# Moving peaks, additions and splits between engines at the seam of two matrix products

## The edit

All eight peaks of W are taken on ScalarE (VectorE had the last one). The addition of tile 2 moves from GpSimd to VectorE, and GpSimd's additions 3 to 7 wait until b is split. On VectorE the peaks and the scale of W, the split of A and `sum_x1(7)` change places with their neighbours; `split_hct(0)` comes before `split_b`. On ScalarE `split_ar` goes ahead of `make_y(0)`, `split_w(0)` ahead of the first yT, `split_b` ahead of slice 3, and `gate_weight(t)` ahead of `make_y(t + 1)`. On TensorE the exchange of the W peaks moves from k = 2 to k = 0 of tile 7, the transposes of y of tile 0 from tile 6 to k = 3 of tile 7, six filling matmuls follow tile 7, and within the second product `narrow(0)` and some transposes move. Left out below are the removed definition of the VectorE `peak_w` and the list of semaphores.

```diff
@@ -135,8 +135,9 @@
         AR_BANK = 2
         HCT = slice(256, 256 + P)
         LAST_PIECES = ((0, H), (H, H + H // 2), (H + H // 2, D))
-        PEAKS = 2 + K - 1
+        PEAKS = 2 + K
         FIRST = 2
+        FIRST_ADDS = 3
 
         quant_in = sem("quant_in")
         x0_half = sem("x0_half")
@@ -176,7 +177,7 @@
             return (x_quantised, t + 1) if t < FIRST else (x_quantised_pool, t + 1 - FIRST)
 
         def ready_x1(t):
-            return (x1_ready_first, t + 1) if t < FIRST else (x1_ready, t + 1 - FIRST)
+            return (x1_ready_first, t + 1) if t < FIRST_ADDS else (x1_ready, t + 1 - FIRST_ADDS)
 
         def staged(n):
             return stage_in[n % RING], 16 * (n // RING + 1)
@@ -296,10 +297,9 @@
             quantise_x(6)
             quantise_x(7)
             scale_y(0, 2)
-            add_corr(2)
+            pool.wait_ge(b_lo_ready, 1)
             add_corr(3)
             scale_y(2, 3)
-            pool.wait_ge(w_lo_ready, K)
             add_corr(4)
             scale_y(3, 4)
             for t in range(5, T):
@@ -402,28 +402,27 @@
             for k in range(4):
                 peak_w(k)
             make_corr(1)
-            for k in range(4, 7):
+            for k in range(4, K):
                 peak_w(k)
+            split_ar()
             make_y(0)
-            split_ar()
+            split_w(0)
             split_first_yt()
-            split_w(0)
             split_w(1)
             split_w(2)
             make_y(1)
+            split_b()
             for k in range(3, K):
                 split_w(k)
-            split_b()
             gate_weight(0)
             split_yt(1)
             split_hct(0)
             sum_row(0)
             sum_row(1)
             for t in range(1, T):
+                gate_weight(t)
                 if t + 1 < T:
                     make_y(t + 1)
-                gate_weight(t)
-                if t + 1 < T:
                     sum_row(t + 1)
                 split_hct(t)
                 if t + 1 < T:
@@ -573,7 +567,6 @@
 
             def peaks_w():
                 dve.wait_ge(peaks_act, PEAKS)
-                dve.wait_ge(w_peak_vec, 1)
                 then(nc.vector.tensor_reduce(top_w[:, :], peak[:, 2:2 + K], AX.X, ALU.max))
                 spread(top_w[:, :], 2).then_inc(w_diag_ready, 1)
 
@@ -701,29 +694,29 @@
             sum_x1(4)
             take_a1t(6)
             scale_ar()
+            add_corr(2)
             sum_x1(5)
-            peak_w(7)
+            peaks_w()
             take_a1t(7)
-            peaks_w()
             scale_w()
+            split_ar()
             sum_x1(6)
+            split_w(0)
             split_first_yt()
-            split_w(0)
-            sum_x1(7)
             split_w(1)
             split_w(2)
-            split_ar()
             split_w(3)
-            split_w(4)
+            sum_x1(7)
             dve.wait_ge(iota_ready, 1)
             nc.vector.tensor_copy(expert[:, :], expert_i[:, :]).then_inc(expert_ready, 1)
+            split_w(4)
             split_w(5)
             dve.wait_ge(expert_ready, 1)
             gate_tile(0)
             split_w(6)
             split_w(7)
+            split_hct(0)
             split_b()
-            split_hct(0)
             split_yt(1)
             statistics_y(2)
             add_bias(0)
@@ -817,14 +810,14 @@
             pe.wait_ge(ones_ready, 2)
             for _ in range(WARM_UP):
                 nc.tensor.matmul(ps[:, COLSUM_BANK, 0:3 * P], ones16[:, 0:P], ones16[:, :], start=True, stop=True)
-            def keep_busy(count):
+            def keep_busy(count, bank):
                 for _ in range(count):
-                    nc.tensor.matmul(ps[:, 0, 0:3 * P], ones16[:, 0:P], ones16[:, :], start=True, stop=True)
+                    nc.tensor.matmul(ps[:, bank, 0:3 * P], ones16[:, 0:P], ones16[:, :], start=True, stop=True)
 
             column_sums(0, 0)
-            keep_busy(6)
+            keep_busy(6, 0)
             column_sums(0, 1)
-            keep_busy(4)
+            keep_busy(4, 0)
             pe.wait_ge(ident16_ready, 1)
             transpose_a1(0)
             column_sums(0, 2)
@@ -850,7 +843,7 @@
                 pe.wait_ge(a1t_ready, t + 1)
                 pe.wait_ge(x1_summed, t - 1)
                 for k in range(K):
-                    if t == T - 1 and k == 2:
+                    if t == T - 1 and k == 0:
                         pe.wait_ge(w_diag_ready, 1)
                         nc.tensor.matmul(ps[:, PEAK_W_BANK, 0:P], ones_b[:, :], diag[:, 2, :],
                                          start=True, stop=True).then_inc(w_peaks_done, 1)
@@ -865,12 +858,13 @@
                         nc.tensor.matmul(ps[:, PEAK_BANK, 0:2 * P], ones_b[:, :],
                                          diag[:, 0:2, :].rearrange("p g n -> p (g n)"),
                                          start=True, stop=True).then_inc(ar_peaks_done, 1)
-                    if t == T - 2 and k == 7:
+                    if t == T - 1 and k == 3:
                         pe.wait_ge(ar_scale_ready, 1)
                         transpose_y(0)
                     if t + 1 < T and k == 4:
                         transpose_a1(t + 1)
 
+            keep_busy(6, 5)
             pe.wait_ge(x1_summed, T - 1)
             pe.wait_ge(first_half_lo, 1)
             for k in range(K):
@@ -878,14 +872,14 @@
                     pe.wait_ge(yt_lo_ready, 1)
                 pe.wait_ge(w_lo_ready, k + 1)
                 wide(0, k, False)
-                if k == 4:
+                if k == 3:
                     pe.wait_ge(x1_summed, T)
                     pe.wait_ge(yt_lo_ready, 1)
                     pe.wait_ge(ar_lo_ready, 2)
                     narrow(0)
+                if k == 3:
+                    transpose_y(1)
                 if k == 5:
-                    transpose_y(1)
-                if k == 7:
                     transpose_hc(0)
             pe.wait_ge(b_lo_ready, 1)
             lora(0, stop=True)
@@ -899,7 +893,7 @@
                     wide(t, k, k == K - 1)
                     if k == 2:
                         transpose_hc(t)
-                    if k == 3:
+                    if k == (5 if t == 1 else 3):
                         transpose_y(t + 1)
                     if k == 5:
                         lora(t)
```

More of the change, by code:

```diff
@@ L153, in xattn_ffn @@
         x_scaled, x_measured, x_quantised = (sem(n) for n in ("x_scaled", "x_measured", "x_quantised"))
-        x_quantised_pool, x1_ready_first, w_peak_vec = sem("x_quantised_pool"), sem("x1_ready_first"), sem("w_peak_vec")
+        x_quantised_pool, x1_ready_first = sem("x_quantised_pool"), sem("x1_ready_first")
         a1_transposed, a1t_ready = sem("a1_transposed"), sem("a1t_ready")
@@ L530, in add_corr @@
                                         ALU.add).then_inc(x1_ready_first, 1)
[L532 to L535, removed]
             def spread(peaks, i):
```

## The computation

```python
q1 = fake_quant(layernorm(x), x1_scale, x1_zp)      # 8 bit
q2 = fake_quant(ctx, x2_scale, x2_zp)
x = x + q1 @ q2
xf = layernorm(x)
logits = xf @ W_router.T                            # 8 experts
combine = normalised top 2 of softmax(logits)
h = einsum("nd,erd->ner", xf, A_stack) * combine[..., None]   # rank 16
x = x + xf @ W_base.T + b_base + einsum("ner,eor->no", h, B_stack) * 2.0
```

## Where the time went without the edit

| | |
|---|---|
| time, median of 3 | 185.98 us (185.98 to 186.04) |
| profiled execution: its time, span | 187.33 us, 185.5 us |
| mean granted clock of TensorE | 0.972 |
| busy PE, DVE, ACT, POOL | 166.9 (90%), 119.7 (65%), 73.6 (40%), 61.2 us (33%) |
| chain that ended last | PE 62%, DVE 27%, issue 5%, POOL 3% |

### Its profile

One profiled execution on the slowest core, in us unless ns is written; L12 is line 12 of the kernel. 1 busy time (PEld: TensorE's weight loads), 2 busy tenths in 40 slices (PEclk: granted clock), 3 DMA queues, 4 the chain that ended last, 5 costly groups with the idle time before them and its releaser, 6 DMA issues.

```text
span 185.5 us, 2626 instructions
## 1 busy us (share of the span) xinstructions
PE 166.9 (90%) x964; PEld 89.8 (48%) x964; DVE 119.7 (65%) x276; ACT 73.6 (40%) x98; POOL 61.2 (33%) x141
## 2 busy tenths in 40 slices
PE   6879889899974896894999999999999999999992
PEld 3444334455631344461556556556556556556541
DVE  7894579999989947774824934833843842822821
ACT  3096357999849902315222222223123123120000
POOL 8804776888840000056180072062040040000000
PEclk9999999999999589998799999999999999999999
DMA  5999999999400000000200200300200200200211
GB/s 116 398 419 410 410 408 408 410 410 409 178 0 2 0 0 4 0 0 0 113 0 5 113 0 0 117 0 0 113 4 0 113 0 0 114 3 0 112 59 57
DMA packets 6780, 22.74 MB, mean 123 GB/s; under 512 B 880, under 2 KB 1136, under 8 KB 6768
## 3 DMA queue, kind: packets, MB, share of 16 engines
q1 hardware_dynamic: 6624, 22.58, 31.2%
q10 hardware_dynamic: 144, 0.00, 0.0%
HBM read 18.38 MB, written 4.19 MB: 122 GB/s over the span
## 4 chain that ended last, share of the span: by engine, by line
PE 62%; DVE 27%; issue 5%; POOL 3%; ACT 0%; DVEq 0%; POOLq 0%
PE ps L812 44%; PE ps L802 5%; PE ps L772 4%; DVE xs L520 3%; PE ps L781 3%; DVE bnx L451 2%; DVE w_lo L591 2%; DVE bnx L449 2%; DVE a_t L513 2%; PE ps L795 2%; PE ps L793 2%; PE ps L794 2%; DVE diag L538 2%; DVE xs L529 2%; POOL root L248 1%
## 5 line engine op out<-in xcount | busy, mean ns | idle before, releaser
L812 PE MATMUL ps<-w_hi,yt_hi 128*128 128x512 f16 x128 | 41.2, 394 | 5.0 <-DVE w_lo L591 5.0
L812 PE MATMUL ps<-w_hi,yt_lo 128*128 128x512 f16 x128 | 40.8, 391 | 0.0
L812 PE MATMUL ps<-w_lo,yt_hi 128*128 128x512 f16 x128 | 40.8, 391 | 0.0
L772 PE MATMUL ps<-a,a_t 128*128 128x512 f16 x128 | 31.2, 379 | 1.8 <-DVE a_t L513 1.0
L247 POOL TENSOR_SCALAR root<-mvy 128x1 f32<-128x1 f32 (+1 forms) x7 | 1.5, 218 | 72.3 <-DVE mvy L445 72.2
L619 DVE MAX8 top<-ps 128x8 f32<-128x8 f32 x8 | 1.4, 174 | 37.1 <-PE ps L795 37.1
L318 ACT ACTIVATE a<-stage,prm,inv_s 128x1024 uint8<-128x1024 f32 x16 | 19.4, 1240 | 10.3 <-DMA stage<-in_ctx_kv 10.2
L812 PEld LDWEIGHTS ps<-w_hi,yt_lo 128*128 128x128 f16 x128 | 12.8, 100 | 16.0 <-issue 1.6
L812 PEld LDWEIGHTS ps<-w_lo,yt_hi 128*128 128x128 f16 x128 | 12.9, 101 | 15.9 <-issue 2.1
L812 PEld LDWEIGHTS ps<-w_hi,yt_hi 128*128 128x128 f16 x128 | 11.9, 101 | 17.6 <-issue 6.0
L772 PEld LDWEIGHTS ps<-a,a_t 128*128 128x128 f16 x128 | 11.9, 98 | 15.7 <-DVE a_t L513 2.5
(11 more groups left out here) (134 smaller groups left out, 273.8 us busy)
## 6 DMA issues: line engine op xcount, KB each, us to landing
stage<-in_ctx_kv SPq DMA_DIRECT2D x16, 512.0 KB, 13.5
stage<-in_w_t SPq DMA_DIRECT2D x8, 512.0 KB, 10.7
xs<-in_x SPq DMA_DIRECT2D x7, 512.0 KB, 13.8
out_dram<-xs SPq DMA_DIRECT2D x7, 512.0 KB, 2.7
ar_raw<-in_ar_t SPq DMA_DIRECT2D x1, 544.0 KB, 15.5
xs<-in_x SPq DMA_DIRECT2D x2, 256.0 KB, 3.7
b_raw<-in_b_t SPq DMA_DIRECT2D x1, 512.0 KB, 11.2
bias_sb<-in_bias SPq DMA_DIRECT2D x1, 512.0 KB, 12.0
```

The costliest lines, as they stand in the source:

```text
L772: last = nc.tensor.matmul(ps[:, s1_bank(t) + h, :], a1_t[:, t % 4, k, :], a2[:, n, h * H:(h + 1) * H], start=k == 0, stop=k == K - 1)
L812: ins = nc.tensor.matmul(ps[:, OUT_BANK[p] + h, :], part, rhs[:, k, h * H:(h + 1) * H], start=k == 0 and part is hi and rhs is w_hi, stop= ...
```

## Forecast, written ahead of the run

TensorE was taken as the bound once tile 1 of the second product runs, VectorE's splits and small chains before that. 185.98 - 6.2 - 4.5 = 175.3, plus 0.5 for short waits: 175.8 us, range 174.3 to 178.8.

## Measured

Change in run time: -5.0%.

The changed kernel takes 176.57 us (176.57 to 176.59, four runs) against 185.98 us; the ratio is 0.9497, 95% interval 0.948 to 0.9513. The forecast was 175.8 us, 174.3 to 178.8.

A forecast was written before the change was run, and what follows sets the result against it.

The forecast's parts named there:

- VectorE held by GpSimd: Spread of the W peak on VectorE: 2.25 us, ending with GpSimd's two additions, would take 0.1 us with GpSimd held.
- VectorE's chain as the bound of tile 0: From W scale at 52.7, 18.6 us of VectorE work: b split and LoRA products at 71.8, not 78.01; gain 6.2 us.
- TensorE's waits for the low parts of W in tile 0: The 5.0 us of waits for w_lo would shrink to about 2 us.
- The wait in tile 1: TensorE's 2.76 us wait for hc goes with the exponential first; tile 1 takes 14.2 us instead of 18.7, gaining 4.5.
- the base of the sum: Whole kernel: both gains were taken from 185.98 us, 185.98 - 6.2 - 4.5 = 175.3 us.
- The 0.5 us added for short waits: Added to the 175.3 us sum for short waits that had been summed away.
- The size of a fall: If the granted clock still falls to half in tile 0, about 3 us come back.
- The filling matmuls: With six of them, the 2.5 us gap that preceded the granted clock of 0.50 is gone.
- The strongest way to slower: Short gaps halve the clock through tiles 0 and 1, held additions delay y of tiles 2 and 3 by 3 us each: 187 us.

## Afterwards

### Why the prediction was right, and where it slipped

**What decided the time.** At an unfallen clock the change is worth 7.8 us (184.4 to 176.6), in two parts that the runs separate. The order on ScalarE, the gate exponential of tile 1 ahead of y of tile 2, is worth 3.0 us: alone in the kernel before it gave 181.44 us at the clock at which that kernel takes 184.43, and taken back in the changed kernel it gave 179.68 instead of 176.57. The seam between the two products is worth the other 4.9 us: tile 1 starts at 73.03 us, and at 77.91 in the kernel before with that order alone. VectorE makes the seam shorter: the exchange of the W peak comes 2.1 us earlier, 1.2 of them because no GpSimd addition holds VectorE's spread of that peak, and 2.8 us of VectorE's waits are gone, ahead of the gate (1.9) and of the low part of hct (0.9). Another 1.6 us of the 9.4 between the medians go with falls of TensorE's clock that the changed kernel no longer has.

**VectorE held by GpSimd: right.** The prediction said that the 2.25 us spread of the W peak (VectorE writes the peak on a diagonal for the exchange) lasted as long as GpSimd's additions and would shrink to 0.1 us. It takes 0.25 us. With GpSimd's addition of tile 3 let loose again it took 1.49 us and ended with that addition (51.71 and 51.66 us), and the time rose by 1.3 us in the run without a fall. The Trainium skill ("SBUF — State Buffer", section "SBUF: two separate sides") says that VectorE and GpSimd share a pair of ports under an exclusive lock, held for a whole instruction while the other engine blocks, and that this concerns VectorE operations in a two-port mode, or with two inputs in SBUF against a GpSimd operation that reads SBUF. The traces agree, both ways: GpSimd's 128x2 multiplication took 1.11 us instead of 0.19 under VectorE's addition, which reads two inputs from SBUF, and 0.19 us beside a VectorE sum that reads one input from PSUM. In which mode the spread ran, no trace here shows.

**VectorE's chain as the bound of tile 0: right.** The prediction added 18.6 us of VectorE's operations to 52.7, allowed for some waiting, and put the end of the split of b at 71.8; the LoRA products behind it start at 71.54. A chain almost without idle time was the condition: the product with A put back behind k = 4 opened 1.93 us of idle time on VectorE and cost 2.1 us, while taking out filling matmuls on TensorE cost nothing (176.63 us). TensorE's waits for the low parts of W in tile 0, forecast to shrink from 5.0 to about 2 us, shrank to 1.1.

**The wait in tile 1: right.** TensorE was forecast to find hc ready and to take 14.2 us for tile 1. It takes 14.19, and the trace shows no wait of TensorE from there to the end.

**The step that slipped: the base of the sum.** The prediction took two gains, 6.2 us up to tile 1 and 4.5 us in it, from the median time, 185.98. But it had read them in the profiled execution, which took 187.33 us, as its clock fell in tile 0 and in tile 1; runs near the median's time have a mean clock of 0.981 instead of its 0.972. In that execution the gains are 6.4 us (79.46 to 73.03) and 4.3 us (18.51 to 14.19). The prediction had taken the end of tile 1 at 98.13, where tile 2 starts at 97.97 in the trace, so its 18.7 is 0.2 too much; that the two small errors cancel in the sum of 10.7 is luck. At an unfallen clock the same two gains are 4.9 and 3.0 us; the rest of the 10.7 was clock. Taken from the execution's own time the sum is 187.33 - 10.7 = 176.6, the time measured. The 0.5 us added for short waits had no object, and it hid part of the slip.

**The size of a fall** was put too high as well. The prediction said that about 3 us would come back if the clock fell in tile 0. In the kernel before, a fall there put the LoRA products at 78.01 us, where a trace at an unfallen clock has them at 76.46: 1.6 us. A fall in tile 1 costs 1.4 to 1.7 us (181.08 and 181.37 against 179.68).

**The filling matmuls: wrong as a cause.** The prediction credited them with ending the gap ahead of the fall. The changed kernel without them has a gap of 1.55 us, keeps its clock and its time. What shortened the gap is that W's scale and the first splits are ready earlier: the first low part of W starts at 55.32 instead of 57.12 us. In the kernel before, 14 filling matmuls kept the clock in tile 0 of the profiled execution, but the 2.73 us wait in tile 1 then brought a fall there, and the time did not change (ratio 1.0016, interval 0.9969 to 1.0063).

**The strongest way to slower** had short gaps holding the clock at half, and y of tiles 2 and 3 late. Neither came: y of tile 2 is made at 78.00 to 79.24 us and transposed at 82.34, that of tile 3 at 89.50 to 90.72 and 93.93.

What stays open: of the 2.1 us by which the exchange comes earlier, 1.2 us are the hold of GpSimd's addition of tile 3, as the run without that hold shows; the other 0.8 us were not divided between the addition of tile 2 and the place of the last W peak. The addition of tile 2 did not hold the spread in the kernel before: of the two additions it was the first, and it ended near 50.7 us, where the spread started at 50.88. What its move to VectorE is worth was not tested. Nor was the place of `split_hct(0)` ahead of `split_b` tested alone, to which the 0.9 us belong that VectorE no longer waits for hct.

### What to carry to other kernels

Subtract gains read in a profile from that execution's own time, not from the median of other runs, and look at its granted clock first: a gain may hold a fall that the median does not have. In a strictly ordered list, put the short operation that another engine waits for ahead of the long one that nobody needs yet; here 0.3 us ahead of 1.2 us was worth 3.0 us, the 1.2 us and the wait for its input together. Take each supposed cause away alone: filling matmuls that looked like the cure of a clock fall were worth nothing here. When a tiny VectorE operation lasts microseconds and ends with a GpSimd one, move the GpSimd work out of the way.

### What the runs showed of the hardware that was not expected

- One binary, one chip, three times: 184.4, 186.1 and 187.4 us, at mean granted clocks of 1.000, 0.981 and 0.972. The Trainium skill ("TensorE: Matmul & The Clock Gate", section "What's actually happening") says that the gate judges TensorE's activity in a free-running window, which does not start with the kernel. Runs that differ in nothing else agree with that, but no run here shows the window.
- In profiled runs the clock fell to 0.50 after TensorE's waits of 2.09 us (GpSimd's addition let loose), of 2.54 us (before, tile 0) and of 2.73 to 2.80 us (tile 1). By their mean clock only a part of the runs of each kernel had a fall: three of four with the addition let loose, seven of twelve of the kernel before, which has both of the other waits, eight of ten of that kernel with the filling matmuls, and two of four of the changed kernel with the exponential put back. After a wait of 1.55 us it did not fall in four runs. Behind the 2.54 us wait it once held at 1.00 through tile 0, in the profiled run of the kernel before with the order on ScalarE as its only change.
- A lower mean clock is not always paid for: one run of that last kernel had 0.988 and took 181.44 us, where the three at 1.000 took 181.43 to 181.52.
- The hold between VectorE and GpSimd acts both ways, 0.19 to 1.11 us on GpSimd and 0.25 to 2.25 us on VectorE, and not for every pair: a VectorE copy from PSUM took 0.74 us beside GpSimd's addition of tile 2, as long as with GpSimd idle.
